# Queries and keys of a neighbourhood attention pass through DRAM as stacks of 96 rows instead of three parts of 128

## The chip, the cores and the metric

The kernel runs on the 8 cores of one Trainium2 chip. Every core does the first three layers in full and the last layer for its own 12 of 96 image rows; the cores do not talk to each other. The time is that of the slowest core in device microseconds, and the figure for the kernel before is the median of three runs.

## What is computed

The input is one image of 128 channels and 96 x 96 pixels. Four layers follow, each adding to x what it computes of the group-normalised x. The change is in the first, an attention in which each block of 2 x 2 queries looks at 8 x 8 keys spaced by two. Cut to that layer:

```python
qkv = conv3x3_depthwise(_gn(x), qkv_w) + qkv_b            # 3 x 128 channels
q, k, v = to_heads(qkv)                                   # 8 heads of 16 channels
logits = einsum('bijnd,bipjqnd->bijnpq', q * 16 ** -0.5, k_win)
attn = softmax(logits over the 64 keys)
out = einsum('bijnpq,bipjqnd->bijnd', attn, v_win)
x = x + einsum('bchw,oc->bohw', out, proj_w) + proj_b
```

The second layer passes messages from image row to image row, the third is a 3 x 3 convolution, the fourth a deformable convolution.

## The kernel before

Scores are wanted at nearly float32 accuracy from bf16 matmuls. So each query and each key is split into three bf16 parts whose sum is the float32 value, and the product of the two sums is kept to six of its nine terms. `Q_PARTS = (0, 0, 0, 1, 1, 2)` and `K_PARTS = (0, 1, 2, 0, 1, 0)` say which parts meet in each of the six slots. A head has 16 channels, so six slots are a contraction over 96 rows (`STACK`), to which 22 rows of masks are added. A score matmul (`scores`, L1181) thus reads `Qst` and `Kst` with 118 partitions: slot s holds in its partitions 16 s to 16 s + 15 the 16 channels of its part, for all 8 heads side by side.

The convolution leaves channel c = 16 h + d of head h on partition c. Moving head h from its 16 partitions to the free axis, and copying a part into two or three slots, is done by way of DRAM.

Keys come in six units of 8 sub-rows (384 positions). PE computes the convolution of a unit (`depthwise`, L1125). ScalarE evicts it twice, as float32 (`kf`, L924) and as the first bf16 part (L925); GpSimd subtracts (L608), ScalarE rounds the rest to the second part (L911), and GpSimd makes the third (L613) and raises `k_split`. ScalarE works in an order written out by hand (`L0_ORDER`, L405). The parts of a unit lie in `Ksp`, of which there are two, so ScalarE waits at L923, before unit n, until the out transfer of unit n-2 has landed (`k_out0`, `k_out1`). SP sends a unit out with one DMA of 288 KB to `kparts[i]`, three parts of 128 rows (L469), and loads the unit before it with six DMAs of 96 KB, each to 16 partitions of `Kst` (L479).

Queries come in 12 rows (`TR`) of 768 columns. ScalarE (`query_round`, L867) and GpSimd split a row into three parts in `Qsp`, again two buffers. SP sends it out with one DMA of 576 KB (`queries_out`, L482) and loads it with six DMAs of 192 KB, each to 16 partitions of `Qst[tr % 2]` (`queries_slots`, L486). `queries_first` (L496) waits for the out to have landed, and for rows 2 on until the scores of row tr-2 are done with the buffer.

The loop has 72 tiles, six to a row. For a tile, PE transposes the softmax of the tile (L1209), does the scores of the tile after the next (L1197), weighs the values (L1222) and projects the tile before (L1252). SP's order in the loop (L543 to L555) is also written out: for each tile it waits until a buffer of values is free and loads the values four tiles ahead of the one that PE has just finished (`values_in`, L515); at fixed tiles it puts in the next row's queries. The row goes out at tc = 0, slots 0 to 2 and a mask are loaded at tc = 1, slots 3 to 5 at tc = 2. PE asks for the row at L1185, at the first scores of the row.

At tile 0 PE waits for all keys (`k_in`, L1256) and row 0's queries. The first six slots of the loop have extra matmuls with no use (`keep_warm`, L1228).

Of the kernel before, what the change touches and what calls it, by code (L numbers as in the profile page):

```python
# [20 lines left out]
BF16 = mybir.dt.bfloat16  # L21

C, H, W = 128, 96, 96
# [16 lines left out]
HEADS, HD, KS = 8, 16, 8  # L40
SUB = 48
QR, QC = 4, 8
TR, TC = SUB // QR, SUB // QC
KR = KC = 4 + KS - 1
KEYS = KR * KC
ROWQ = TC * 128
# [5 lines left out]
Q_PARTS = (0, 0, 0, 1, 1, 2)  # L52
K_PARTS = (0, 1, 2, 0, 1, 0)
STACK = HD * len(Q_PARTS)
KDIM = STACK + KR + KC
KP = SUB
# [88 lines left out]
def build_program(nc, d, consts, first, qmask, kmask, xq, kparts, qparts, values, out):  # L145

    with ExitStack() as ctx:
# [43 lines left out]
        Kst = work[:, 0:HEADS * KP * KP // 2].bitcast(BF16).rearrange("p (h n) -> p h n", h=HEADS)  # L191
# [18 lines left out]
        for name, n in (("fsm", C), ("att", C), ("off", 2 * C), ("proj", C)):  # L210
# [10 lines left out]
        KB = 8 * KP  # L221
        Ksp = [work[:, o5 + 3 * KB // 2 * i:o5 + 3 * KB // 2 * (i + 1)].bitcast(BF16).rearrange("p (j a b) -> p j a b", j=3, b=KP)
               for i in range(2)]
# [10 lines left out]
        Qst = [x.bitcast(BF16).rearrange("p (h n) -> p h n", h=HEADS) for x in Qraw]  # L234
# [98 lines left out]
        S = {n: sem(n) for n in names}  # L333
# [96 lines left out]
        def _(sp):  # L430
# [35 lines left out]
            for i in range(6 + 1):  # L466
                if i < 6:
                    sp.wait_ge(S["k_split"], i + 1)
                    sp.dma_start(kparts[i].rearrange("j c n -> c j n"),  # L469
                                 Ksp[i % 2].rearrange("p j a b -> p j (a b)")).then_inc(S[f"k_out{i % 2}"], 16)  # L470
                if i == 1:
                    sp.wait_ge(S["qkvw_ready"], 1)
                if i >= 1:

                    k = i - 1
                    sp.wait_ge(S[f"k_out{k % 2}"], 16 * (k // 2 + 1))
                    for slot, part in enumerate(K_PARTS):
                        at = 8 * k * KP
                        sp.dma_start(Kst[HD * slot:HD * (slot + 1), :, at:at + KB],  # L479
                                     kparts[k, part].rearrange("(h d) n -> d h n", d=HD)).then_inc(S["k_in"], 16)  # L480

            def queries_out(tr):  # L482
                sp.wait_ge(S["q_split"], 2 * tr + 2)
                sp.dma_start(qparts[tr % 2].rearrange("j c n -> c j n"), Qsp[tr % 2]).then_inc(S["q_out"], 16)

            def queries_slots(tr, lo, hi):  # L486
                for slot, part in enumerate(Q_PARTS[lo:hi], lo):
                    sp.dma_start(Qst[tr % 2][HD * slot:HD * (slot + 1)],
                                 qparts[tr % 2, part].rearrange("(h d) n -> d h n", d=HD)
                                 ).then_inc(S[f"q_in{tr % 2}"], 16)  # L490

            def x_in(tr):
                sp.dma_start(X[:, 8 * W * tr:8 * W * (tr + 1)], xf[:, 8 * W * tr:8 * W * (tr + 1)]
                             ).then_inc(S[f"x_back{tr % 2}"], 16)

            def queries_first(tr):  # L496
                sp.wait_ge(S["q_out"], 16 * (tr + 1))
                if tr < 2:

                    sp.wait_ge(S["kv_ps"], Q_FREE[tr])  # L500
                if tr >= 2:

                    sp.wait_ge(S["s_ready"], TC * (tr - 1))
                queries_slots(tr, 0, 3)
                if tr >= 2:
                    m = qmask[0:KR, ROWQ // 2 * tr:ROWQ // 2 * (tr + 1)]
                    sp.dma_start(Qstf[tr % 2][STACK:STACK + KR], m.unsqueeze(1).broadcast_to([KR, HEADS, ROWQ // 2])
                                 ).then_inc(S[f"qr_in{tr % 2}"], 16)

            def queries_in(tr):  # L510
                queries_first(tr)
                queries_slots(tr, 3, 6)
                x_in(tr)

            def values_in(n):  # L515
# [27 lines left out]
            for n in range(TILES0):  # L543
                values_in(n)
                if n == 1:
                    queries_in(1)
                tr, tc = divmod(n - VBUFS + 2, TC)
                if 1 <= tr < TR - 1 and tc == 0:
                    queries_out(tr + 1)
                if 1 <= tr < TR - 1 and tc == 1:  # L550
                    queries_first(tr + 1)
                if 1 <= tr < TR - 1 and tc == 2:
                    queries_slots(tr + 1, 3, 6)
                if 1 <= tr < TR - 1 and tc == 5:
                    x_in(tr + 1)  # L555

# [257 lines left out]
        def _(act):  # L814
# [52 lines left out]
            def query_round(tr, j):  # L867


                if j == 0:  # L870
                    if tr < Q_BANDS * 2:
                        act.wait_ge(S["q_ready"], tr // 2 + 1)
                    else:
                        act.wait_ge(S["qc_ev"], Q_CHUNKS)
                    if tr >= 2:
                        act.wait_ge(S["q_out"], 16 * (tr - 1))
                else:
                    act.wait_ge(S["q_split"], 2 * tr + 1)
                nc.scalar.activation(Qsp[tr % 2][:, j].rearrange("p (u a b) -> p u a b", a=8, b=8),
                                     Xr[:, 8 * tr:8 * tr + 8, :].rearrange("p a (u b) -> p u a b", b=8), ACT.Copy  # L880
                                     ).then_inc(S["q_round"], 1)
# [15 lines left out]
            for what, n in L0_ORDER:  # L897
                if what == "load":
                    next_band(n)
                elif what == "job":  # L900
                    transposed(range(n, n + 1))
                elif what == "round":
                    query_round(*n)
                elif what == "root":
                    act.wait_ge(S["l1c_var"], 1)
                    nc.scalar.activation(lsd, lv, ACT.Sqrt).then_inc(S["l1c_sd"], 1)
                elif what == "band":
                    finish_band(n)
                elif what == "kr":
                    act.wait_ge(S["k_rest"], n + 1)  # L910
                    nc.scalar.activation(kpart[n % 2][1], kf[n % 2], ACT.Copy).then_inc(S["k_round"], 1)  # L911
                elif what == "wofs":
                    act.wait_ge(S["wt_ps"], EARLY + 1)
                    nc.scalar.activation(wofs[:], ps[:, 0, 0:C], ACT.Copy).then_inc(S["wt_ev"], 1)
                elif what == "vt":
                    values_out(n)
                elif what == "k":
                    act.wait_ge(S["kv_ps"], n + 1)
                    src = ps[:, 4 + n % 2, 0:384].rearrange("p (a b) -> p a b", b=SUB)
                    if n >= 2:  # L920

                        act.wait_ge(S["k_split"], n - 1)
                        act.wait_ge(S[f"k_out{n % 2}"], 16 * (n // 2))  # L923
                    nc.scalar.activation(kf[n % 2], src, ACT.Identity, bias=kb)  # L924
                    nc.scalar.activation(kpart[n % 2][0], src, ACT.Identity, bias=kb).then_inc(S["k_ev"], 1)  # L925
                elif what == "v":
                    nc.scalar.activation(vB[:, n], ps[:, 6 + n % 2, 0:384], ACT.Identity, bias=vb_
                                         ).then_inc(S["v_ev"], 1)
                else:
                    act.wait_ge(S["qc_ps"], n + 1)  # L930
                    at = (BAND * Q_BANDS + ROWS * n) * W
                    nc.scalar.activation(X[:, at:at + ROWS * W], ps[:, 2 + n % 2, 0:ROWS * W], ACT.Identity, bias=qb,
                                         scale=HD ** -0.5).then_inc(S["qc_ev"], 1)
# [160 lines left out]
        def _(pe):  # L1094
# [86 lines left out]
            def scores(n):  # L1181

                tr, tc = divmod(n, TC)
                if tc == 0:
                    pe.wait_ge(S[f"q_in{tr % 2}"], 16 * 6 * (tr // 2 + 1))  # L1185
                    if tr < 2:
                        pe.wait_ge(S[f"qm_in{tr % 2}"], 16)
                    else:
                        pe.wait_ge(S[f"qr_in{tr % 2}"], 16 * (tr // 2))
                if n >= 2:  # L1190

                    pe.wait_ge(S["s_sub"], n - 1)
                for h in range(HEADS):
                    keys = Kst[0:KDIM, h].rearrange("p (a b) -> p a b", b=KP)
                    for e in range(2):
                        u = 2 * tc + e
                        i = mm(ps[64 * e:64 * e + 64, 2 * (n % 2) + h // 4, 128 * (h % 4):128 * (h % 4) + KEYS],  # L1197
                               Qst[tr % 2][0:KDIM, h, 64 * u:64 * u + 64],
                               keys[:, window(tr):window(tr) + KR, window(u):window(u) + KC], start=True, stop=True)
                i.then_inc(S["s_ready"], 1)  # L1200
# [52 lines left out]
                       ).then_inc(S["pj_ps"], 1)  # L1253


            pe.wait_ge(S["k_in"], 16 * 6 * 6)  # L1256
            pe.wait_ge(S["km_in"], 16)
            scores(0)
            scores(1)
# [614 lines left out]
```

## Time and profile before

| | |
|---|---|
| median of three runs | 1314.42 us (1310.75 to 1318.03) |
| the profiled execution | 1315.31 us |
| span of its slowest core, core 0 | 1313.2 us |
| spans of its eight cores | 1297.9 to 1313.2 us |
| TensorE busy on core 0 | 1152.3 us (88%) |
| DMA moved by core 0 | 64.52 MB |

The span runs from the first to the last instruction of a core; the execution's time has about 2 us more. The granted clock is given as a share of 2.4 GHz. "SPq" and "ACTq" are a sequencer's own instructions, issues of DMAs among them. "Issue" as a releaser means that the engine waited for nothing that the profile shows. A DMA's landing is the moment at which its semaphore is full.

### The profile page before, as it was taken

What the parts mean: (1) busy time and instruction counts of PE and PEld (TensorE: products, weight loads), DVE (VectorE), ACT (ScalarE), POOL (GpSimd) and SP (SyncE); (2) the same over time, 40 slices, a digit from 0 to 9 for tenths busy, and PEclk for the clock granted to TensorE, in tenths of its full rate; (3) what the DMA queues carried; (4) which work ended last, traced back from release to release, by engine and by line L of the source; (5) the groups of instructions that cost most, each with busy time, mean ns of one, the idle gap of its engine ahead of it and who ended that gap; (6) DMA issues with size and microseconds to landing.
All of it is one profiled execution on the core that took longest, in us unless ns stands there. A gap on an engine that the chain in (4) does not pass through costs nothing.

```text
span 1313.2 us, 36428 instructions; the slowest of 8 cores (1297.9 to 1313.2 us)
## 1 busy us (share of the span) xinstructions
PE 1152.3 (88%) x16072; PEld 990.1 (75%) x16072; DVE 821.0 (63%) x1355; ACT 433.4 (33%) x837; POOL 453.2 (35%) x410
## 2 busy tenths in 40 slices
PE   0988999999997999999999997699676999999997
PEld 0744788888886888888888885355376999999996
DVE  6835887786994111112333335955648999999996
ACT  1444666665764200000100001000024655555542
POOL 0336563111200700001000000954236777777751
PEclk9975998786998999999999999799897999999998
DMA  9489568667655000000000000000000000000000
GB/s 241 97 196 206 110 137 130 115 137 120 128 108 178 2 2 2 2 2 3 2 3 2 3 3 1 0 1 0 1 0 1 1 1 1 7 1 1 8 0 7
DMA packets 56579, 64.52 MB, mean 49 GB/s; under 512 B 14903, under 2 KB 52209, under 8 KB 55911
## 3 DMA queue, kind: packets, MB, share of 16 engines
q1 hardware_dynamic: 46487, 56.57, 20.3%
q10 hardware_dynamic: 9440, 4.28, 1.4%
q8 instruction: 127, 2.08, 0.7%
q0 software_dynamic: 496, 1.35, 0.6%
q14 instruction: 29, 0.24, 0.1%
HBM read 50.24 MB, written 11.94 MB: 47 GB/s over the span
## 4 chain that ended last, share of the span: by engine, by line
PE 75%; DVE 9%; issue 5%; DMA 4%; POOL 3%; ACT 1%; DVEq 1%; SPq 1%; POOLq 0%; ACTq 0%
PE ps L1285 25%; PE ps L1403 14%; PE ps L1321 6%; PE ps L1388 6%; PE ps L1222 5%; PE ps L1209 4%; DVE pad L1612 4%; PE ps L1147 3%; PE ps L1197 3%; POOL work L702 2%; DMA pad<-qparts 2%; PE ps L1252 2%; PE ps L1354 2%; DMA XG<-in_x 1%; PE ps L1247 1%
## 5 line engine op out<-in xcount | busy, mean ns | idle before, releaser
L1285 PE MATMUL ps<-pad,w1T 128*64 128x96 f32 x6840 | 326.1, 249 | 34.0 <-DVE pad L1612 34.0
L1285 PEld LDWEIGHTS ps<-pad,w1T 128*64 128x64 f32 x6840 | 290.4, 136 | 68.8 <-DVE pad L1612 67.0
L1403 PE MATMUL ps<-Fwin,pad 128*128 128x176 f32 x1296 | 220.2, 316 | 10.6 <-issue 5.7
L1612 DVE SCALAR_TENSOR_TENSOR pad<-ps,pad 128x96 f32<-128x96 f32 x190 | 48.9, 258 | 284.2 <-PE ps L1285 284.2
L1403 PEld LDWEIGHTS ps<-Fwin,pad 128*128 128x128 f32 x1296 | 196.2, 192 | 12.5 <-issue 7.1
L786 POOL TENSOR_TENSOR pad<-pad 128x768 f32<-128x768 f32 x108 | 160.8, 1489 | 84.0 <-PE ps L1388 64.6
L702 POOL TENSOR_TENSOR work<-pad 128x392 f32<-128x392 f32 (+1 forms) x52 | 72.8, 1432 | 195.1 <-DVE pad L1488 195.1
L1050 ACT ACTIVATE pad<-ps 128x384 f32<-128x384 f32 x216 | 94.3, 488 | 92.9 <-PE ps L1388 92.6
L1553 DVE TENSOR_REDUCE pad<-ps 128x8 f32<-128x968 f32 x72 | 83.7, 1163 | 40.0 <-PE ps L1197 39.8
L1388 PE MATMUL ps<-cst,pad 128*128 128x128 f32 x693 | 98.0, 277 | 12.0 <-POOL pad L786 7.4
L818 ACT ACTIVATE tiny<-tiny 128x1 f32<-128x1 f32 x4 | 0.8, 203 | 320.6 <-DVE tiny L1479 320.6
L945 ACT ACTIVATE pad<-ps 121x512 f32<-121x512 f32 x144 | 79.5, 595 | 73.8 <-PE ps L1209 73.0
L1388 PEld LDWEIGHTS ps<-cst,pad 128*128 128x128 f32 x693 | 84.7, 143 | 14.3 <-POOL pad L786 8.1
L1222 PE MATMUL ps<-pad 121*64 121x17 f32 x2304 | 87.4, 218 | 7.5 <-issue 7.5
L1222 PEld LDWEIGHTS ps<-pad 121*64 121x64 f32 x2304 | 79.9, 147 | 17.5 <-issue 10.3
L1209 PE MATMUL ps<-cst,work 128*121 128x128 f32 x576 | 88.1, 301 | 2.3 <-issue 2.3
L1558 DVE TENSOR_TENSOR work<-ps,pad 128x968 f32<-128x968 f32 x72 | 84.0, 1167 | 5.4
L1209 PEld LDWEIGHTS ps<-cst,work 128*121 128x121 f32 x576 | 77.6, 205 | 3.4 <-issue 2.5
L1812 DVE TENSOR_TENSOR wcmT<-ps,wcmT 128x1056 f32<-128x1056 f32 x54 | 67.7, 1253 | 9.5 <-PE ps L1403 8.5
L938 ACT ACTIVATE work<-work 128x968 f32<-128x968 f32 x72 | 72.2, 1002 | 2.3 <-DVE work L1558 2.3
L1147 PE MATMUL ps<-pad,w2T 32*32 32x384 f32 x1440 | 68.3, 560 | 3.1 <-issue 2.9
L1812 DVE TENSOR_TENSOR w2T<-ps,wcmT 128x1056 f32<-128x1056 f32 x54 | 67.9, 1257 | 4.9 <-PE ps L1403 1.7
(219 smaller groups left out, 1610.3 us busy)
## 6 DMA issues: line engine op xcount, KB each, us to landing
pad<-qparts SPq DMA_DIRECT2D x72, 192.0 KB, 6.5
qparts<-work SPq DMA_DIRECT2D x12, 576.0 KB, 3.8
pad<-values SPq DMA_DIRECT2D x48, 128.6 KB
XG<-in_x SPq DMA_DIRECT2D x4, 1152.0 KB, 12.9
XG<-in_x SPq DMA_DIRECT2D x12, 384.0 KB, 4.4
work<-in_L_conv_feat_s SPq DMA_DIRECT2D x1, 4096.0 KB
work<-kparts SPq DMA_DIRECT2D x36, 96.0 KB, 4.3
values<-work ACTq DMA_DIRECT2D x12, 204.0 KB, 4.7
```

The lines of the kernel that those rows point to most:

```text
L702: nc.gpsimd.tensor_tensor(dsts[k], d[a], d[b], op).then_inc(ready, 1)
L786: nc.gpsimd.tensor_tensor(PR[c % 2].rearrange("p (s a b) -> p s a b", a=WA, b=WB), HU[par][:, sl, :].unsqueeze(3).broadcast_to([C, CH, WA, ...
L1050: nc.scalar.activation(dst, src, ACT.Copy).then_inc(S["t_ev"], 1)
L1147: m = mm(ps[o:o + QUAD, bank, 0:384], qkvT[lanes, t, QUAD * j:QUAD * j + QUAD], src, start=(t == 0), stop=(t == TAPS - 1))
L1209: i = nc.tensor.transpose(ps[0:KEYS, 4 + j, 128 * q:128 * q + 128], Sx[n % 2][:, 4 * j + q], ident)
L1222: i = mm(ps[64 * e:64 * e + 64, 6 + n % 2, 256 + VW * h:256 + VW * h + VW], PT[0:KEYS, 128 * h + 64 * e:128 * h + 64 * e + 64], VT[n % VBU ...
L1285: m = mm(ps[o, bank, 0:W], w1T[:, t, o], rows[:, src, t:t + W], start=False, stop=(t == 8))
L1388: i = nc.tensor.transpose(ps[0:rows_out, 6 + k % 2, 128 * j:128 * j + 128], s, ident)
L1403: i = mm(ps[:, 3 * (c % 2) + j // 2, 256 * (j % 2):256 * (j % 2) + WINS * CPG], PTS[(2 * c + j // 3) % 4][0:WK, 128 * (j % 3):128 * (j % 3 ...
L1558: V.tensor_tensor(Sx[par], sc, smax[par].unsqueeze(2).broadcast_to([C, HEADS, KEYS]), ALU.subtract).then_inc(S["s_sub"], 1)
L1612: V.scalar_tensor_tensor(out=rw, in0=ps[:, bank, 0:W].unsqueeze(1), scalar=0.0, in1=rw, op0=ALU.max, op1=ALU.add).then_inc(S["row_new"], 1)
L1812: V.tensor_tensor(GM[c % 2].rearrange("p (s c w) -> p s c w", s=CH, w=WINS), ps[:, 3 * (c % 2):3 * (c % 2) + 3, :].rearrange("p b (s n) -> ...
```

## The change

The DRAM tensors are laid out as the score matmul wants them: 96 rows, and in each row the 8 heads one after the other. The out transfer is cut by slot, so a part that stands in three slots is written three times; the load is a single DMA of 96 partitions. In DRAM a row of `qparts` is now 12 KB without a gap, and so it is in `Qst`; in `Kst` a head's positions of one unit (768 bytes) lie apart from the next head's.

```diff
                     sp.wait_ge(S["k_split"], i + 1)
-                    sp.dma_start(kparts[i].rearrange("j c n -> c j n"),
-                                 Ksp[i % 2].rearrange("p j a b -> p j (a b)")).then_inc(S[f"k_out{i % 2}"], 16)
+                    for slot, part in enumerate(K_PARTS):
+                        sp.dma_start(kparts[i, HD * slot:HD * (slot + 1)].rearrange("d h n -> h d n"),
+                                     Ksp[i % 2][:, part].rearrange("p a b -> p (a b)")
+                                     ).then_inc(S[f"k_out{i % 2}"], 16)
...
-                    sp.wait_ge(S[f"k_out{k % 2}"], 16 * (k // 2 + 1))
-                    for slot, part in enumerate(K_PARTS):
-                        at = 8 * k * KP
-                        sp.dma_start(Kst[HD * slot:HD * (slot + 1), :, at:at + KB],
-                                     kparts[k, part].rearrange("(h d) n -> d h n", d=HD)).then_inc(S["k_in"], 16)
+                    sp.wait_ge(S[f"k_out{k % 2}"], 16 * 6 * (k // 2 + 1))
+                    at = 8 * k * KP
+                    sp.dma_start(Kst[0:STACK, :, at:at + KB], kparts[k]).then_inc(S["k_in"], 16)
...
             def queries_out(tr):
                 sp.wait_ge(S["q_split"], 2 * tr + 2)
-                sp.dma_start(qparts[tr % 2].rearrange("j c n -> c j n"), Qsp[tr % 2]).then_inc(S["q_out"], 16)
-
-            def queries_slots(tr, lo, hi):
-                for slot, part in enumerate(Q_PARTS[lo:hi], lo):
-                    sp.dma_start(Qst[tr % 2][HD * slot:HD * (slot + 1)],
-                                 qparts[tr % 2, part].rearrange("(h d) n -> d h n", d=HD)
-                                 ).then_inc(S[f"q_in{tr % 2}"], 16)
+                for slot, part in enumerate(Q_PARTS):
+                    sp.dma_start(qparts[tr % 2, HD * slot:HD * (slot + 1)].rearrange("d h n -> h d n"),
+                                 Qsp[tr % 2][:, part]).then_inc(S["q_out"], 16)
...
             def queries_first(tr):
-                sp.wait_ge(S["q_out"], 16 * (tr + 1))
+                sp.wait_ge(S["q_out"], 16 * 6 * (tr + 1))
...
-                queries_slots(tr, 0, 3)
+                sp.dma_start(Qst[tr % 2][0:STACK], qparts[tr % 2]).then_inc(S[f"q_in{tr % 2}"], 16)
...
-                if 1 <= tr < TR - 1 and tc == 2:
-                    queries_slots(tr + 1, 3, 6)
...
-    kparts = nc.dram_tensor("kparts", (6, 3, C, 8 * KP), BF16, kind="Internal").ap()
-    qparts = nc.dram_tensor("qparts", (2, 3, C, ROWQ), BF16, kind="Internal").ap()
+    kparts = nc.dram_tensor("kparts", (6, STACK, HEADS, 8 * KP), BF16, kind="Internal").ap()
+    qparts = nc.dram_tensor("qparts", (2, STACK, HEADS, ROWQ), BF16, kind="Internal").ap()
```

The waits elsewhere are counted anew: ScalarE's on `k_out` (L923) and `q_out` (L876) want six times as many, PE's on `q_in` (L1185) and `k_in` (L1256) a sixth.

## Rows read from the trace of the kernel before

**Rows 1.** The page's first line: span, and the range over the cores.
```profile
span 1313.2 us, 36428 instructions; the slowest of 8 cores (1297.9 to 1313.2 us)
```

**Rows 2.** Windows of core 0 by stage: busy us (instructions), granted clock, DMA share, GB/s.
```profile
31.00:88.00 57.00, 48.89 (x1322) 34.56 (x1326) 31.76 (x17) 28.14 (x42) 17.04 (x13) 0.97 0.59 133
88.00:121.00 33.00, 28.81 (x168) 10.07 (x162) 20.44 (x13) 10.80 (x17) 17.27 (x12) 0.50 1.02 231
121.00:406.00 285.00, 269.14 (x4280) 232.00 (x4280) 228.26 (x432) 181.20 (x310) 76.65 (x47) 0.89 0.64 119
406.00:1313.00 907.00, 804.84 (x10308) 712.81 (x10308) 518.80 (x849) 208.46 (x466) 339.07 (x328) 0.96 0.03 9
```

**Rows 3.** Chain of waits, core 0, 28 to 130 us: start us, us, what.
```profile
54.55 2.66 DMA kparts<-work
...
63.13 5.87 DMA kparts<-work
...
72.06 3.40 DMA kparts<-work
...
120.88 1.84 PE ps L1197 x32
```

**Rows 4.** Timeline of ScalarE, core 0: start us, us, what, [idle before <- releaser].
```profile
83.26 0.58 ACT L924 ACTIVATE work<-ps,vec 128x384 f32<-128x384 f32 x1 [1.36 <-issue]
```

**Rows 5.** Timeline of SP, core 0, 190 to 205 us.
```profile
191.86 0.51 SPq L484 DMA_DIRECT2D qparts<-work  x1
...
195.63 1.27 SPq L488 DMA_DIRECT2D pad<-qparts  x3
...
198.42 2.05 SPq L488 DMA_DIRECT2D pad<-qparts  x3
```

**Rows 6.** Timeline of PE, core 0, 209 to 226 us.
```profile
209.47 0.66 PE L1197 MATMUL ps<-work,pad 118*64 118x121 bf16 x16 [0.78 <-DMA pad<-qparts]
...
210.31 0.47 PE L1222 MATMUL ps<-pad 121*64 121x17 f32 x9
211.38 1.47 PE L1222 MATMUL ps<-pad 121*64 121x17 f32 x23 [0.61 <-issue]
...
216.57 1.90 PE L1222 MATMUL ps<-pad 121*64 121x17 f32 x32
...
222.01 1.11 PE L1222 MATMUL ps<-pad 121*64 121x17 f32 x32
```

**Rows 7.** Waits of PE: total us, times, longest: core 0 (two), core 1 in loop, before.
```profile
PE ps L1222 <- issue: 7.5, 4, 3.4
PE ps L1197 <- DMA pad<-qparts: 2.9, 3, 1.4
...
PE ps L1197 <- DMA pad<-qparts: 5.1, 6, 1.3
...
PE ps L1197 <- DMA pad<-qparts: 3.7, 1, 3.7
```

**Rows 8.** Windows of core 0 in a row's out and in; columns as in rows 2.
```profile
193.00:195.00 2.00, 2.00 (x40) 1.88 (x40) 1.93 (x2) 1.18 (x3) 1.86 (x2) 1.00 0.91 329
198.00:206.00 8.00, 8.00 (x143) 6.97 (x142) 7.63 (x17) 6.21 (x11) 3.95 (x3) 1.00 1.06 131
```

**Rows 9.** DMA issues of the page: count, KB each, median us to landing.
```profile
pad<-qparts SPq DMA_DIRECT2D x72, 192.0 KB, 6.5
qparts<-work SPq DMA_DIRECT2D x12, 576.0 KB, 3.8
```

**Rows 10.** Tile kparts, L479, 78.9 to 83.1 us: issue ns, first and last; landing.
```profile
L479 SPq DMA_DIRECT2D work<-kparts x6: 431/482/1542, 78.9 to 82.6; - x6
...
DMA to landing us min/median/max: 3.2/3.6/4.3
```

**Rows 11.** Chain of waits, core 0, 245 to 262 us: two tiles at full clock.
```profile
252.30 1.04 PE ps L1222 x32
...
255.55 1.04 PE ps L1222 x32
```

More of the change, by code:

```diff
@@ L511, in queries_in @@
                 queries_first(tr)
-                queries_slots(tr, 3, 6)
                 x_in(tr)
@@ L875, in query_round @@
                     if tr >= 2:
-                        act.wait_ge(S["q_out"], 16 * (tr - 1))
+                        act.wait_ge(S["q_out"], 16 * 6 * (tr - 1))
                 else:
@@ L922, in _ @@
                         act.wait_ge(S["k_split"], n - 1)
-                        act.wait_ge(S[f"k_out{n % 2}"], 16 * (n // 2))
+                        act.wait_ge(S[f"k_out{n % 2}"], 16 * 6 * (n // 2))
                     nc.scalar.activation(kf[n % 2], src, ACT.Identity, bias=kb)
@@ L1184, in scores @@
                 if tc == 0:
-                    pe.wait_ge(S[f"q_in{tr % 2}"], 16 * 6 * (tr // 2 + 1))
+                    pe.wait_ge(S[f"q_in{tr % 2}"], 16 * (tr // 2 + 1))
                     if tr < 2:
@@ L1253, in slot @@
                        ).then_inc(S["pj_ps"], 1)
-            pe.wait_ge(S["k_in"], 16 * 6 * 6)
+            pe.wait_ge(S["k_in"], 16 * 6)
             pe.wait_ge(S["km_in"], 16)
```

## The prediction

> **What bounds the kernel now.** I read the page's head first: core 0 is the slowest of eight cores, which differ by 15 us [rows 1]. Then busy time by stage on that core: four fifths of the span is TensorE work outside the change; the change touches two stretches, the keys (31 to 121 us) and the tile loop (121 to 406 us) [rows 2]. From 406 us on nothing that the diff names runs.
>
> In the first stretch the chain of waits is a loop that goes round once per unit of keys: ScalarE rounds a unit, GpSimd splits it, SP sends it to DRAM, and ScalarE may not overwrite the staging buffer for the unit after the next before that transfer has landed. Three landings of 2.66, 5.87 and 3.40 us stand in the chain [rows 3]; at the fourth ScalarE sat idle 1.36 us until something that the profile does not name [rows 4], which by the code is L923, the same wait. So every microsecond by which a unit's out lands later is passed on four times, to the scores of tile 0 at 120.88 us [rows 3]. The loads of keys (six per unit) do not stand in core 0's chain.
>
> In the tile loop a row of queries goes out to DRAM and comes back as six loads, split over two tiles. Of one row: out issued at 191.86 us, first three loads at 195.63, the other three from 198.42 to 200.47 [rows 5]. PE came to the next row's first scores and idled 0.78 us, until 209.47 [rows 6]. I call the moment of the out's issue T: the loads had landed at T+17.6, PE was there at T+16.8. Over the loop PE idles so for 2.9 us in 3 rows on core 0, and 5.1 us in 6 rows on core 1, which besides waited 3.7 us for row 0 [rows 7].
>
> **How fast each kind of transfer is.** While a row goes out (128 partitions) the core moves 329 GB/s with its DMA engines 91% busy; while it comes back in pieces of 16 partitions they are fully busy at 131 GB/s for 8 us [rows 8]. The medians of the page's DMA issues agree: 576 KB out in 3.8 us, 192 KB in in 6.5 us [rows 9]. 576 KB at 329 GB/s is 1.8 us, so a transfer has about 2.0 us beside its bytes.
>
> **The change, part by part.**
>
> Keys out, one transfer of 288 KB becomes six of 96 KB (576 KB in all: parts are written once per slot). SP issues a piece every 0.42 us (three in 1.27 us [rows 5]), so the last starts 5 x 0.42 = 2.1 us later than the single one did. If the extra bytes hide behind that, a unit lands 2.1 us later; if they come on top, at the 1.1 us by which 576 KB take longer than the unloaded 2.66 us for 288 KB [rows 3, 9], 3.2. Below 2.1: the last piece is smaller, 192 KB less at 329 GB/s, which gives 0.6 back: 1.5. The far end is what six pieces of 96 KB take coming in: first issue at 78.9, last at 82.6, at most 4.3 us to land: 8.0 us [rows 10], 4.6 more than the out of that unit took (3.40). I take 2.6, the middle of 2.1 and 3.2, since an out reads 128 partitions like the outs measured. ScalarE's wait passes it on four times: **+10.4 us**; bounds +6.0 and +18.4. Queued behind that wait on ScalarE are the evictions of values and queries, the second rounding and the transposed values' eviction (L888), for which PE's next transposes wait; so nothing covers it on core 0. On core 1, where PE stood 3.7 us waiting for row 0's queries [rows 7], that much of it is covered.
>
> Keys in, six issues become one of 96 partitions; its pieces in SBUF stay 768 bytes, since a head's keys lie apart there. SP saves about 3.7 us per unit (78.9 to 82.6 [rows 10]) and spends 2.1 more on the out. That is off core 0's chain; I cost it at nothing, and the cover is the PE work up to 120.88 us. Row 0's own path (out of unit 5, its load, queries out, queries in) loses 2.6 and the query row's 1.8 (below) and gains SP's issues and a faster in; it stays behind PE's 10.4 later arrival.
>
> Queries out, 576 KB in one become 1152 KB in six: five more issues (2.1 us of SP), and 1152 KB at 329 GB/s is 3.5 + 2.0 = 5.5 us against 3.8; the other end is the rate of the loads now, 1152 KB at 131 GB/s = 8.8 + 2.0 = 10.8 us. I take 5.5 (same partitions, same direction as the row measured).
>
> A rule speaks against this. The Trainium skill, "DMA: Bandwidth & Descriptors", section "Why a DMA increments its semaphore by 16 and not by 1", says that a transfer uses the largest number of engines up to 16 that divides the slowest dimension of both sides. The new DRAM side begins with 8 heads, so by it an out would run on 8 of 16. Estimated from that page and rows 8, at half the rate, a query row's out would be 9.0 us and a unit's out 5.3, which leaves the keys' term where it is and narrows the queries' margin. No row here shows how many engines one transfer uses.
>
> Queries in, six loads in two groups become one of 96 partitions and 12 KB each, issued where the first group was. Bounds: 1152 KB at 329 GB/s, 5.5 us, and at 131 GB/s, 10.8 us. I take 5.5: the slow rows are all of 16 partitions, and this one is nearer to the out's 128. The row is then there at T + 5.5 + 0.4 + 5.5 = T+11.4, 5.4 us before PE. With either term at its far end it is T+16.7, just in time; with both it is T+22, 5.2 us late in each of ten rows, which I leave out of the range. So the idle time goes: **-2.9 us** on core 0. The first of the three waits is followed by two tiles at half the granted clock (1.2 instead of 2.4 GHz): PE's L1222 starts 6.3 and 5.4 us apart there [rows 6] and 3.25 at full clock [rows 11]; without the wait that saves 3.0 + 2.2, less 0.6 that is another stall [rows 6]: about **-4.5 us**. What is late next is the softmax chain, one tile behind, which holds 3.3 us per tile as it does now.
>
> The wait on the out (L497) is up to 1.7 us longer, and the value loads of the next tiles are queued behind it on SP. PE's L1222 needs them; they are issued three tiles, 9.8 us, ahead, so this costs nothing, and 5 us more if out is at its far end would still fit. ScalarE's own wait on a row's out (L876) comes a row later. GpSimd's queue is not touched; x_in and the mask keep their places.
>
> Sum for core 0: 1315.3 (its time; the median of the runs is 0.9 lower) + 10.4 - 2.9 - 4.5 = 1318.3, as a median **1317**. Core 1 by the same terms: 1304.5 + 10.4 - 3.7 - 5.1 = 1306.1, so core 0 stays the slowest.
>
> **Rivals.**
>
> *Relief* (faster). The loop's DMA engines are full for 8 us of the 20 that six tiles of 3.3 us take [rows 8, 11]; PE has four idle spells inside L1222, 7.5 us, with nothing that the profile names [rows 7], none of them at a row's first scores. If they come from what the full queues delay, a faster in takes half of them (3.7 us) and the two slow tiles after each (2 x 4.6). With the low keys term: 1315.3 + 6.0 - 7.4 - 3.7 - 9.2 - 0.9 = 1300. For it: the spell in [rows 6] lies where slow tiles begin. Against: the outs grow by what the ins save.
>
> *Slow outs* (slower). The six pieces go out no faster than six pieces now come in. The place is L923's wait: 4 x 4.6 = 18.4 us; the query row comes at T+16.7, so of the 7.4 us half is gained: 1315.3 + 18.4 - 3.7 - 0.9 = 1329. It decides once a unit's six pieces need over 7 us. For it: twice the bytes, and pieces of 192 KB now take longer to land than 576 KB in one [rows 9]. Against: 329 GB/s of the present out, which reads the same 128 partitions. By the rule of the Trainium skill, "DMA: Bandwidth & Descriptors", told above, eight engines of 16 would be one way to part of it.
>
> *Nothing*: another core, with its own cover of 3.7 us, sets the end, or the two sides cancel: 1314.
>
> **Numbers.** The sum as told 0.50 (its own range 1313 to 1327, from 6.0 to 12.8 for the keys and 7.4 to nothing for the queries), relief 0.20, slow outs 0.22, nothing 0.08. A measurement of this kernel tells about 0.5% (6.6 us) from no change: under 1308 is faster, over 1321 slower. Faster 0.20; slower 0.22 and 0.13 of the sum's own range, 0.35; same the rest, 0.45. Range 1300 to 1334: from relief's figure to slow outs with some lost query time.
>
> **What would show it.** Right: L924's idle time on ScalarE up by about 2.6 us at each of three named waits; tile 0's scores on core 0 near 131 us; DMA at over 200 GB/s where the row comes in; no PE wait of L1197 on qparts in the loop. Wrong: a unit's out landing in under 4 or over 7 us; PE waits for qparts at every row; waits of L1222 on the value loads; the L1222 idle spells gone.

## The result, and the profile after

The changed kernel takes 1333.54 us (median of 4 runs, 1325.05 to 1348.69) where the kernel before takes 1312.59 (4 runs, 1307.79 to 1318.03): a ratio of 1.0165, 95% interval 1.0099 to 1.0232. It is slower by some 17 to 22 us: in the longest of the four runs one die had a lower clock, the other three have a median of 1329.78 us, and the ratio is of such undisturbed runs alone. The forecast was 1317, no change; 1333.5 lies at the upper end of its range and near the figure of the rival "slow outs", 1329.

Lines L469 to L500 of before are L470 to L500 now: keys out L470, keys in L480, queries out L485, queries in L500. ScalarE's wait stands before L917 (L924 before), the scores are L1190 (L1197), the weighing L1215 (L1222).

The page's first line, of the profiled execution (its own time 1337.3 us, on core 3; compare [rows 1]):

```profile
span 1335.2 us, 36428 instructions; the slowest of 8 cores (1309.6 to 1335.2 us)
```

**Keys.** The chain of waits on core 3, with the six issues of a unit and the landing that released ScalarE (start us, us, what):

```profile
55.95 0.71 SPq L470
57.33 0.61 SPq L470
...
59.27 4.23 DMA kparts<-work
...
73.00 4.26 DMA kparts<-work
...
84.54 3.51 DMA kparts<-work
...
94.33 4.94 DMA kparts<-work
...
116.36 7.80 DMA kparts<-work
```

Unit 0 is issued from 55.95 us and lands at 59.27 + 4.23 = 63.50: 7.5 us, against 2.66 in [rows 3]. The landing stood in core 0's chain three times before. On core 3 it now stands at units 0 to 3, the four that ScalarE waits for, and at the last unit, which SP must see landed before it loads it. Line L470 on the same core (issue ns min/median/max; then who waited for it: us, times), and the windows of the unit's out (busy us of each engine, granted clock, DMA share, GB/s):

```profile
L470 SPq DMA_DIRECT2D kparts<-work x36: 570/610/2597, 56.0 to 116.4; - x36
...
  ACT work L917: 30.6, 4
```
```profile
58.00:60.00 2.00, 2.00 (x77) 1.52 (x60) 1.93 (x2) 0.00 (x0) 0.00 (x0) 1.00 0.47 137
60.00:62.00 2.00, 2.00 (x86) 1.77 (x74) 1.93 (x2) 0.00 (x0) 0.00 (x0) 1.00 0.39 117
62.00:63.50 1.50, 1.50 (x71) 1.19 (x54) 1.43 (x2) 0.00 (x0) 0.00 (x0) 1.00 0.04 8
```

An issue takes 0.61 us, where the sum took 0.42 from one to the next. The DMA engines are 47% busy around the last issue, which is over at 59.27 us, and 39% in the two microseconds after 60, with pieces still queued. That fits half of the engines at work. The share in such a window alone does not show it, though: the kernel with 128 rows first, below, has 0.46 and 0.47 in two windows of its out. The keys of before with a padded tensor, also below, settle it. Most of the bytes are over near 62 us; what is left then moves at 8 GB/s, and ScalarE goes on at 63.5.

ScalarE's waits for these landings add up to 30.6 us in four, against 17.8 us in four on the same core before: 12.8 more. Tile 0's scores on core 3, before and now, with PE's idle time ahead of them:

```profile
130.96 1.84 PE L1197 MATMUL ps<-work,pad 118*64 118x121 bf16 x32 [5.14 <-DMA pad<-qparts]
...
145.54 1.84 PE L1190 MATMUL ps<-work,pad 118*64 118x121 bf16 x32 [8.91 <-DMA pad<-qparts]
```

PE itself is there 10.8 us later (136.63 us against 125.82), and then waits 3.8 us longer for row 0's queries. Averaged over the eight cores the first scores come at 143.1 us instead of 125.8, 17.3 us later: 13.9 us are PE's own later arrival, and 3.4 us the longer wait for row 0 (6.5 against 3.1). All eight cores now stand in that wait, core 0 for 8.1 us, where it did not wait for row 0 before.

**Queries.** The queue of SP on core 3, one row; PE at that row's first scores; and PE's waits in the loop (us in total, times, longest), core 3 and then core 1:

```profile
196.47 4.94 SPq L485 DMA_DIRECT2D qparts<-work  x6
...
206.11 0.33 SPq L500 DMA_DIRECT2D pad<-qparts  x1
```
```profile
215.13 0.91 PE L1190 MATMUL ps<-work,pad 118*64 118x121 bf16 x16 [0.26 <-DMA pad<-qparts]
```
```profile
PE ps L1190 <- issue: 9.0, 5, 2.6
PE ps L1190 <- DMA pad<-qparts: 6.2, 3, 4.0
...
PE ps L1190 <- issue: 13.0, 6, 3.1
...
PE ps L1215 <- issue: 1.2, 1, 1.2
```

With T the first issue of the row's out, the load is issued at T+9.6 and PE gets the row at T+18.7. In this row PE stands only 0.26 us, as earlier stalls have made it late too. The unnamed idle spells inside the weighing [rows 7] are nearly gone (the longest on any core is the 1.2 us of core 1); in their place PE stands at L1190, in front of nearly every row. A part of these waits is put down to "issue", nothing that the profile shows: probably they end with the row's mask, whose landing the trace does not give and which is issued behind the same load. Averaged over the cores PE idles 12.9 us at a row's first scores and 0.4 us in unnamed spells elsewhere, together 13.3; before it was 4.5 and 7.7, together 12.2. So the loop from the first scores to the convolutions of the next layer stays as long: 281.4 us, 280.6 before.

The page's DMA issues (count, KB each, median us to landing; compare [rows 9]) and the windows of core 3 in a row's out and in (compare [rows 8]):

```profile
pad<-qparts SPq DMA_DIRECT2D x12, 1152.0 KB, 8.7
```
```profile
198.00:205.00 7.00, 7.00 (x121) 6.13 (x122) 5.74 (x10) 4.43 (x8) 0.47 (x1) 0.91 0.56 187
207.50:214.00 6.50, 6.50 (x120) 5.70 (x119) 6.20 (x13) 5.20 (x10) 4.93 (x3) 1.00 0.85 192
```

The out moves 187 GB/s with 56% of the engines' time, where the single out of before moved 329 with 91%: little more than half of both. The in of 96 partitions takes 8.7 us, not 5.5; its engines are 85% busy at 192 GB/s, so this one is not held to half of them.

### The profile page after: what moved, and what is told of

Same layout as the page of the kernel before. It is cut to its first block, busy times and chain, and to the rows that moved or that the text cites. A ratio compares the mean times of both kernels' runs of the same rounds, so it can differ in the third digit from the quotient of the medians.

```text
span 1335.2 us, 36428 instructions; the slowest of 8 cores (1309.6 to 1335.2 us)
## 1 busy us (share of the span) xinstructions
PE 1148.6 (86%) x16072; PEld 985.9 (74%) x16072; DVE 821.0 (61%) x1355; ACT 433.1 (32%) x837; POOL 453.0 (34%) x410
## 3 DMA queue, kind: packets, MB, share of 16 engines
q1 hardware_dynamic: 44471, 65.41, 17.8%
## 4 chain that ended last, share of the span: by engine, by line
PE 63%; DMA 12%; DVE 10%; SPq 5%; issue 5%; POOL 3%; DVEq 1%; ACT 1%; POOLq 0%; ACTq 0%
PE ps L1278 25%; PE ps L1396 14%; PE ps L1314 6%; PE ps L1381 6%; DMA pad<-qparts 4%; DMA qparts<-work 4%; DVE pad L1605 4%; PE ps L1215 3%; SPq L485 2%; POOL work L695 2%; SPq L470 2%; DMA kparts<-work 2%; PE ps L1347 2%; PE ps L1202 2%; PE ps L1190 1%
## 5 line engine op out<-in xcount | busy, mean ns | idle before, releaser
L938 ACT ACTIVATE pad<-ps 121x512 f32<-121x512 f32 x144 | 78.9, 595 | 59.8 <-PE ps L1202 58.8
L1215 PE MATMUL ps<-pad 121*64 121x17 f32 x2304 | 84.8, 216 | 1.2 <-DMA pad<-values 1.2
L1215 PEld LDWEIGHTS ps<-pad 121*64 121x64 f32 x2304 | 77.7, 145 | 10.5 <-issue 1.5
L1202 PE MATMUL ps<-cst,work 128*121 128x128 f32 x576 | 84.7, 294 | 0.0
L1202 PEld LDWEIGHTS ps<-cst,work 128*121 128x121 f32 x576 | 74.4, 197 | 0.9
L1190 PE MATMUL ps<-work,pad 118*64 118x121 bf16 x1152 | 51.2, 236 | 24.2 <-DMA pad<-qparts 15.1
```

What stands on the lines that cost most here:

```text
L1202: i = nc.tensor.transpose(ps[0:KEYS, 4 + j, 128 * q:128 * q + 128], Sx[n % 2][:, 4 * j + q], ident)
L1215: i = mm(ps[64 * e:64 * e + 64, 6 + n % 2, 256 + VW * h:256 + VW * h + VW], PT[0:KEYS, 128 * h + 64 * e:128 * h + 64 * e + 64], VT[n % VBU ...
```

## The experiments

**Theory H**, formed from these rows: the loss is in the outs, because the DRAM side of each piece begins with 8 heads. Half of the engines serve it and its issue takes longer; ScalarE's wait passes that on four times with the keys, and a row of queries comes too late for the loop to gain. Rivals: the queries carry the loss (Q); twice the bytes or six pieces carry it, whatever the engines (B).

Three groups of kernels ran after the changed one, on different chips; each ratio is against runs of the kernel before in its own group (median 1307.1 us for the first four kernels, 1317.7 for the next four, 1319.4 for the last two). From the profiled execution of each kernel, means over the eight cores: the start of the first matmul of tile 0's scores; from there to the first matmul of the next layer's convolution; PE's idle time in that stretch at a row's first scores, and in unnamed spells at other lines.

| kernel | ratio, 95% interval | tile 0's scores, us | loop, us | idle at a row, us | other unnamed, us |
|---|---|---|---|---|---|
| before | 1 | 125.8 | 280.6 | 4.5 | 7.7 |
| changed | 1.0165 (1.0099 to 1.0232) | 143.1 | 281.4 | 12.9 | 0.4 |
| keys alone | 1.0181 (1.0133 to 1.0230) | 142.4 | 280.1 | 4.8 | 8.1 |
| queries alone | 1.0070 (1.0042 to 1.0097) | 126.0 | 277.8 | 11.7 | 0.2 |
| both, 128 rows first, six pieces | 0.9948 (0.9913 to 0.9983) | 130.3 | 262.0 | 1.2 | 2.7 |
| the same, three pieces | 0.9944 (0.9904 to 0.9984) | 128.3 | 264.7 | 0.2 | 4.4 |
| keys as before, queries 128 rows first | 0.9867 (0.9831 to 0.9902) | 122.9 | 266.9 | 0.8 | 4.3 |
| keys in three pieces | 1.0033 (0.9994 to 1.0072) | 127.8 | 279.1 | 5.8 | 7.5 |
| the same, 8 heads first | 1.0011 (0.9971 to 1.0051) | 132.3 | 277.9 | 4.8 | 7.6 |
| queries six pieces, 8 heads first | 1.0083 (1.0042 to 1.0124) | 124.5 | 284.8 | 13.3 | 0.5 |
| keys as before (strided in), queries 128 rows first | 0.9870 (0.9826 to 0.9913) | 124.1 | 264.9 | 0.3 | 3.9 |
| queries alone, out a tile earlier | 0.9938 (0.9910 to 0.9966) | 126.3 | 263.4 | 2.8 | 2.3 |

The first column of means scatters: six kernels whose keys go out as before lie between 122.9 and 126.3 us. So a difference of 3 us there says nothing.

### Keys alone, queries alone

The first has the change's lines for keys and those of before for queries, the second the reverse.

> The keys' part of the change alone; queries go as before. Theory H (each out piece runs on half the DMA engines and SP issues pieces 0.65 us apart, so a unit of keys lands some 5 us later, four times in a row): tile 0's scores come at 139 to 146 us on most cores as in the changed kernel (before: 121 to 131), the loop's length is that of before (274 to 291 us), and the time is 1.0 to 1.5% above before. Rival Q (the row of queries in the loop carries the loss): tile 0's scores within 5 us of before and the time within 0.5%.

> The queries' part alone; keys go as before. Theory H: tile 0's scores within 4 us of before, the loop 272 to 288 us long as in the changed kernel, because the waits for the row (some 2 us at each row) take the place of PE's idle spells inside the weighing; the time within 0.6% of before. Rival Q: 1.0 to 1.6% above before.

The keys alone give the whole loss, 1.0181 (1.010 to 1.015 was expected), with tile 0's scores at 142.4 us. The line L470 of that kernel on core 0 looks like that of the changed kernel:

```profile
L470 SPq DMA_DIRECT2D kparts<-work x36: 570/575/2041, 56.7 to 115.6; - x36
...
  ACT work L924: 30.0, 4
```

The queries alone leave the scores where they were and cost 0.7%, a little beyond what was expected; their profiled execution has no longer loop than the row "before", so this 0.7% cannot be placed in it. Rival Q falls. The two parts' losses add up to 2.5%, above the 1.65% of both together, whose interval ends at 2.3%; why is open.

### The same step with 128 rows first in DRAM

The DRAM tensors become `(6, C, 6, 8 * KP)` and `(2, C, 6, ROWQ)`: channel, then slot. An out then begins with 128 rows on both sides. One load of 96 partitions takes the rows in the order (channel, slot), the same for queries and keys.

```diff
-   sp.dma_start(kparts[i, HD * slot:HD * (slot + 1)].rearrange("d h n -> h d n"),
+   sp.dma_start(kparts[i, :, slot],
-   sp.dma_start(Kst[0:STACK, :, at:at + KB], kparts[k])
+   sp.dma_start(Kst[0:STACK, :, at:at + KB],
+                kparts[k].rearrange("(h d) s n -> (d s) h n", h=HEADS))
```

and likewise for queries. Bytes and pieces are those of the change. The second kernel sends three pieces in place of six, with three, two and one slots (`(0, 3), (3, 2), (5, 1)`: first slot, number of slots): for keys the neighbouring slots with parts 0 1 2, 0 1 and 0, for queries those that repeat one part.

> Six pieces out and one in, with the same bytes, but the DRAM tensor lies as (128 channels, 6 slots, positions), so that an out piece's DRAM side begins with 128 channels and not with 8 heads; the stack's rows are ordered by channel, then slot. Theory H: all 16 engines, pieces 0.42 us apart; a unit's out has landed 4.3 to 5 us after its first issue (7.5 in the changed kernel, 2.4 to 2.9 before); tile 0's scores 6 to 10 us later than before; a row's out 5 to 6.5 us instead of 9.6; PE's waits for the row nearly gone; time 0.5% below to 0.5% above before. Rival B (the doubled bytes and the six pieces cost it, however many engines run): landing and time within 0.4% of the changed kernel, 1.3 to 2% above before.

> As e3_wide6, with three pieces out in place of six: slots that hold the same run of parts go in one piece (for queries with the part repeated in the source). Bytes are those of the change. Theory H: a unit's out lands 3.3 to 4.3 us after its first issue, tile 0's scores 3 to 6 us later than before, time 0.2 to 1% below before if the loop keeps what it gains. Rival B by bytes: as the changed kernel, 1.3 to 2% above before; rival B by pieces: half way, 0.8% above.

Both are about 0.5% faster than before, with intervals that end below 1. The line of the keys' out with six pieces, core 0, and the chain's landing of unit 0 there:

```profile
L470 SPq DMA_DIRECT2D kparts<-work x36: 320/440/1423, 56.9 to 103.5; - x36
```
```profile
59.16 1.73 DMA kparts<-work
```

An issue is back at 0.44 us, and unit 0, issued from 56.86, lands at 60.89: 4.0 us instead of 7.5 with the same bytes in the same number of pieces. So bytes and pieces (rival B) cost the scores about 4.5 us of the 17. Theory H had expected more, 6 to 10 us. For queries, SP issues a row's load 6.8 to 7.3 us after the first issue of its out in three rows on core 0 (9.6 in the changed kernel; 5 to 6.5 was expected). What was not expected in this size is the loop: 262.0 us, 18.6 less than before. With rows in time both kinds of idle spells of PE shrink. Three pieces instead of six change nothing that can be told.

### Engines against pieces, on the keys of before

Two kernels of before with the unit's out cut into three pieces, one per part, 288 KB in all. In the second the DRAM tensor has an unused row behind each head's 16, so that its side begins with 8 heads and cannot be merged into 128 rows; the loads leave that row out.

```diff
-   sp.dma_start(kparts[i].rearrange("j c n -> c j n"),
-                Ksp[i % 2].rearrange("p j a b -> p j (a b)"))
+   for j in range(3):                       # second kernel: kparts[i, j, :, 0:HD]
+       sp.dma_start(kparts[i, j], Ksp[i % 2][:, j].rearrange("p a b -> p (a b)"))
```

> The kernel before with the keys' out of a unit cut into three pieces, one per part (288 KB in all, as before; the DRAM side begins with 128 rows). Theory H: only two more issues at some 0.45 us, so a unit's out lands 0.5 to 1.5 us later, tile 0's scores at a mean of 127 to 131 us, ratio 1.000 to 1.005. Rival P (each piece brings a cost of its own, whatever the engines): 2 us or more per unit, scores from 134 us, ratio over 1.006.

> As the kernel with three pieces for a unit of keys, same bytes, but the DRAM tensor has one unused row behind each head's 16, so that the DRAM side of a piece begins with 8 heads. Theory H: half of the engines, DMA share near 0.55 while the pieces go out, issues 0.55 to 0.65 us apart; a unit lands 1.5 to 2.5 us later than with the plain three pieces, tile 0's scores 6 to 10 us later than there (134 to 140 us), ratio 1.005 to 1.011. Rival P (pieces count, engines do not): the same as the plain three pieces within 2 us at the scores, ratio within 0.003 of it.

The line of the out on core 0, first kernel, then second:

```profile
L470 SPq DMA_DIRECT2D kparts<-work x18: 320/434/987, 53.6 to 96.0; - x18
...
  ACT work L925: 17.5, 3
```
```profile
L470 SPq DMA_DIRECT2D kparts<-work x18: 565/574/1390, 54.1 to 97.7; - x18
...
  ACT work L925: 20.1, 4
```

The DMA view of 4.3 us around unit 0's out on core 0, first kernel, then second. Each digit is the engines' busy share in tenths in a fortieth of that time:

```profile
DMA  5000000069840000018960599300000000000000
DMA packets 433, 0.31 MB, mean 72 GB/s; under 512 B 48, under 2 KB 432, under 8 KB 432
```
```profile
DMA  0005000000000253455422644445545553000000
DMA packets 409, 0.31 MB, mean 72 GB/s; under 512 B 24, under 2 KB 408, under 8 KB 408
```

With 128 rows first each piece is a burst that nearly fills the engines, with gaps between issues. With 8 heads first the share stays near one half, with one slice of 0.6, and the pieces run into each other. The data are the same 384 packets of 768 bytes; the small packets are 16 to a piece in the first kernel and 8 to a piece in the second. The changed kernel's unit 0 has 48 of them in six pieces, again 8 to a piece, and the six pieces with 128 rows first have 96. Read as one for each engine that takes part, they show half of the engines at work with 8 heads first.

The padding alone also brings the longer issue (0.57 us against 0.43) and longer waits of ScalarE, 2.6 us on core 0. Tile 0's scores come 4.5 us later than with plain pieces, 6.5 later than before; 6 to 10 between the two was expected, so the size missed. The time does not tell the two apart: both intervals hold 1, and the second lies even lower, where 0.5% more was expected. With the table's other two kernels, the delay of tile 0's scores is:

| a unit's out | 128 rows first | 8 heads first |
|---|---|---|
| 288 KB, three pieces | 2.0 us | 6.5 us |
| 576 KB, six pieces | 4.5 us | 16.6 us |

Neither the bytes nor the heads first make the loss alone; twice the bytes, in twice the pieces, through an out with the heads first do. The 2.0 us lie within the scatter. Bytes and pieces were not separated with the heads first, as no kernel sent 576 KB of keys that way in three pieces.

### Queries with keys untouched: 128 rows first, and 8 heads first

Keys go as before; queries as in the fast kernels with three pieces, and, in the second kernel, in six pieces with the unused row behind each head. In both, the rows of queries stand in the order (channel, slot) and those of keys in the order (slot, channel), so that a score sums other products than the reference's; transfers and matmuls are as many and as large.

> Keys as in the kernel before; queries as in the run with three pieces (DRAM rows of 128 channels with six slots, three pieces out, one load of 96 partitions). Theory H (half of the engines and the longer pitch of the outs made the loss, and the same layout change sent over all engines relieves the tile loop): tile 0's scores as before at a mean of 126 us, the loop from there to the convolutions near 264 us instead of 281, and what was lost to the keys in the run with both parts (2.5 us) comes back: ratio 0.985 to 0.994. Rival L (the loop's gain comes from the keys' layout, through what the keys leave in SBUF or the start of the loop): loop near 278 us as with the changed queries alone, ratio 1.000 to 1.007.

> Keys as in the kernel before; queries in DRAM as 128 channels with six slots, six pieces out and one load of 96 partitions, but with one unused row behind each head's 16 channels, so that the DRAM side of a piece begins with 8 heads: layout of the fast runs, engines of the changed kernel. Theory H: a row's out takes near 10 us again, PE waits for queries at every row, loop near 278 us, ratio 1.000 to 1.008, like the changed queries alone. Rival L2 (it is the order of the rows in DRAM and SBUF that relieved the loop, not the engines of the out): loop near 262 us, ratio under 0.995.

With 128 rows first: loop 266.9 us, ratio 0.9867. With the heads first: loop 284.8 us, ratio 1.0083 (near 278 us and 1.000 to 1.008 was expected), though the load is one of 96 partitions in both. The second kernel has six pieces for three, but six pieces with 128 rows first kept the loop short above (262.0 us). PE's waits in the loop of the second, core 0:

```profile
PE ps L1191 <- issue: 11.0, 6, 3.0
PE ps L1191 <- DMA pad<-qparts: 1.9, 2, 1.1
```

Rivals L and L2 fall: neither the keys' layout nor the order of the rows relieves the loop, but the out that is in time. The loads are no faster in the fast kernel (8.8 us of median on its page, 8.0 in this one).

### The changed queries, issued a tile earlier

The queries alone, as changed, with half of the engines; only the moment of the out moves.

```diff
-   if 1 <= tr < TR - 1 and tc == 0:
-       queries_out(tr + 1)
+   if tr < TR - 2 and tc == TC - 1 and tr >= 0:
+       queries_out(tr + 2)
```

> The changed queries alone (half of the engines, 96 rows in DRAM, keys as before), with the row's out issued one tile earlier, 3 to 6 us. Theory H (the changed queries gain nothing only because the row comes late): PE's waits at a row's first scores fall from 11.7 us to under 4, the idle spells without a name in the weighing stay under 3, the loop falls from 278 us to 265 to 270, ratio 0.988 to 0.997. Rival F (half of the engines hold back the value loads or the instruction flow whatever the moment): idle time only moves to the weighing, loop from 276 us, ratio 1.000 to 1.008.

PE's waits on core 0 in the loop, of this kernel, and of the one with the out where it was; then the loop's windows of both, in that order (columns as in [rows 2]):

```profile
PE ps L1190 <- issue: 2.3, 4, 0.6
PE ps L1215 <- issue: 1.5, 2, 1.2
```
```profile
PE ps L1190 <- issue: 7.7, 4, 2.9
PE ps L1190 <- DMA pad<-qparts: 3.9, 3, 2.3
...
PE ps L1215 <- issue: 0.4, 1, 0.4
```
```profile
127.00:390.00 263.00, 248.77 (x4285) 215.53 (x4284) 229.38 (x441) 183.23 (x311) 70.40 (x43) 0.97 0.61 164
```
```profile
126.00:403.00 277.00, 256.38 (x4281) 222.08 (x4281) 230.25 (x442) 183.47 (x311) 71.21 (x44) 0.93 0.58 156
```

The loop falls to 263.4 us, 14.4 below the same transfers issued a tile later, and the kernel is faster than before. Rival F falls: lateness was what ate the gain. How much of it the kernel of before would get from the same move of its out was not tried. The windows show why 7 us less idle time are worth 14: PE's busy time falls by 7.6 us as well, for nearly the same number of matmuls (4281 and 4285). The granted clock of the stretch rises from 0.93 to 0.97, as fewer tiles run at the lower of the two levels behind a stall [rows 6, 11].

### Both orders paired

The fast queries with keys as before, now with a score's rows paired: the six loads of a unit go to partitions six apart.

```diff
-   sp.dma_start(Kst[HD * slot:HD * (slot + 1), :, at:at + KB],
+   sp.dma_start(Kst[slot:STACK:6, :, at:at + KB],
```

> Queries as in the run with three pieces (128 channels with six slots in DRAM, three pieces out, one load of 96 partitions), keys as in the kernel before except that the six loads of a unit go to partitions six apart, so that queries and keys pair in the order (channel, slot). Theory H: a strided load of 16 partitions is the same transfer, so scores of tile 0 at a mean near 124 us and the loop near 266 us, as with the keys' order unchanged: ratio 0.983 to 0.991, the fastest of these kernels. Rival S (partitions six apart land slower): six loads of a unit take longer, tile 0's scores from 128 us, ratio over 0.992.

1302.32 us, ratio 0.9870: the lowest ratio among the kernels that compute the reference, though its interval touches that of both parts in three pieces. The strided load is no slower (page's DMA issues, this kernel, then the one with plain partitions; in the kernel before these loads of 96 KB took 4.3 us):

```profile
work<-kparts SPq DMA_DIRECT2D x36, 96.0 KB, 4.7
```
```profile
work<-kparts SPq DMA_DIRECT2D x36, 96.0 KB, 4.8
```

Rival S falls. Of the 17 us won, the loop's 15.7 are the bulk, if the kernel before had the table's loop in this group too.

## Why the prediction was wrong

*What bounds the kernel: right.* ScalarE's wait for a unit's landing passes a delay on, unit after unit: on core 3 its waits grew by 12.8 us and PE came to the first scores 10.8 us later.

Three terms of the sum failed. The means over the cores give their sizes.

*Keys out, +10.4: too small.* The place and the factor of four held; the size per unit did not. PE came to tile 0's scores 13.9 us later, 3.5 per unit in place of 2.6. Unit 0 alone, 7.5 us against 2.66, was 4.8 us later, beyond the far end of 4.6. The term was mis-sized in both of its parts. The pitch of 0.42 us was read from loads whose DRAM side begins with 16 rows [rows 5]; an out with the heads first takes 0.57 to 0.65. And the rate was that of an out with 128 rows on both sides; "an out reads 128 partitions like the outs measured" looked at the one side that did not change. The Trainium skill, "DMA: Bandwidth & Descriptors", section "Why a DMA increments its semaphore by 16 and not by 1", has the rule on the slowest dimension of both sides. The runs agree with it: with 8 heads first a piece has 8 small packets in place of 16 and the engines' share stays near one half, and the padded keys slow a transfer whose bytes and pieces stay the same.

The prediction weighed that rule and estimated 5.3 us for a unit's out by it, which "leaves the keys' term where it is". Measured 7.5 for unit 0: the estimate had half the rate and about 2 us beside the bytes, but not the 3.3 us from the first issue to the end of the last (55.95 to 59.27), after which the last pieces still drained for 4.2. For a row of queries the same rule's estimate, 9.0 us, was close: 9.6 measured.

*Row 0's own path, costed at nothing: it cost 3.4 us.* The prediction said that it "stays behind PE's 10.4 later arrival". PE waits for row 0's queries on all eight cores, 6.5 us in the mean against 3.1. With the keys alone it is 5.8, so most of it came with the keys: the last unit's out, which SP must see landed before it goes on, lands 14.2 us later than before on core 3 (124.16 us against 109.93), more than PE's 10.8.

*Queries, -7.4: not gained.* The loop is 0.8 us longer than before. The out took 9.6 us where 5.5 were taken, and the in 8.7 where 5.5 were taken (1152 KB at 192 GB/s alone are 6.0). Together T+18.7 against T+11.4, and PE came at T+16.8. The in went wrong for another reason than the out: it is not held to half of the engines, and reached 192 GB/s, nearer to the loads' 131 than to the out's 329 [rows 8]. The prediction had said that either one alone would be "just in time"; with both, it left the row's lateness "out of the range". Both were slow, and the row was late, by about 2 us rather than the 5.2 named there.

The three misses, 3.5, 3.4 and 8.2 us, are 15 of the 16.5 between forecast and median.

*The rivals.* "Slow outs" had the outcome: 18.4 us for the keys against 17.3 measured at the scores, its point of 7 us per unit against 7.5. That was in part luck: its reason was the pace of the loads, and 17.3 has row 0's wait in it. It still credited 3.7 us to the queries, which did not come, and gave 1329. "Relief" had half of a true mechanism without its condition. With one load for six and rows in time, the unnamed spells fall from 7.7 us to between 2.3 and 4.4, about the half that it took, and the loop is 14 to 19 us shorter, close to the rival's 20.3 (7.4 + 3.7 + 9.2). In the changed kernel the spells went too, and PE's waits for late rows took their place. What causes the spells was not isolated.

*Costed at nothing, and right:* keys in, the value loads behind the longer wait on SP (one PE wait of 1.2 us on core 3 in the whole loop), ScalarE's wait on a row's out. *Missed besides:* that core 0 stays the slowest. Core 3 is; before, core 0 had the earliest scores of all eight (120.9 against the mean of 125.8).

*Open.* Why 0.7% is lost with the queries alone, with no longer loop in the profile. For all four kernels of that group the ratio shows 6 to 12 us more than the scores and the loop add up to, so the row "before", which was not profiled in that group, may be off by as much for them. And the kernel with the earlier out has a loop 17 us shorter than before, of which the ratio shows 8; there too the profile of before is not from that kernel's group, and where the rest went was not settled.

## What to carry to other kernels

When a transfer is turned to another layout, look at the outermost dimension of both its sides, not at the partitions alone; keep one that 16 divides there, and reorder the rows on the side of the load, if both operands of a contraction can share the order. Count the small packets of a transfer in the trace to see how many engines it got. Price several pieces as the pitch of the issues plus what the last one still has to drain, and take both from a row with the same outer dimension. A load that is just late wastes whatever its new form gains elsewhere: before crediting relief in a loop, work out its arrival with the far ends of both transfers, and move its issue first.

## What the runs showed of the hardware

- The same three pieces of 96 KB: issue 0.43 us with 128 rows first in DRAM, 0.57 us with 8 heads first, whose pattern also has a dimension more; which of the two makes the issue longer was not tried. The loads of before, with 16 rows first and as many dimensions in DRAM, take 0.42 [rows 5].
- Small packets of a piece: 16 with 128 rows first, 8 with 8 heads first, for the same bytes.
- Pieces with 8 heads first: 187 GB/s for rows of queries (share 0.56, other transfers included), 137 GB/s for keys (0.47), with pieces queued.
- A load of 1152 KB into 96 partitions kept the engines 85% busy at 192 GB/s, while the out of before moved 329 GB/s at 91% [rows 8]: a busy share does not give the bytes.
- The trace gives no landing for the outs with 8 heads first; what waits on them shows it.
- Loads to 16 partitions six apart land as fast as to 16 side by side: 4.7 and 4.8 us.
